# Bias of the scan step added by VectorE in its scaling pass, from a tile with the bias in all rows

### What is the reference?

```
x = x + graph_layer(layernorm(x))          # masks of 4 relations, weights, bias
h = layernorm(x)                           # 16 x 512 x 128, float32
for _ in range(30):
    h = h + 0.01 * tanh(h)
    h = h * sigmoid(h)
    h = layernorm(h, ln_w, ln_b)           # over the 128 features
    h = h @ W.T + b
x = x + h
```

### What does the change do?

VectorE scales and adds the bias in one instruction per tile (`scalar_tensor_tensor`: times rstd, plus `bias_rows`), so two instructions for chunks 1 and 3 and one for chunks 0 and 2. TensorE keeps the bias matmul only for the second tile of chunks 0 and 2, which ScalarE scales. `bias_rows` is filled once, by one matmul and one ScalarE copy ahead of the scan. TensorE's order loses two of its four bias stages, and the bias of chunk 2 moves one place forward.

```diff
     "pe": (
-        ("product", 1, 1), ("turn", 2, 1), ("bias", 0, 1), ("turn", 3, 1), ("bias", 1, 1), ("product", 2, 1),
-        ("product", 3, 1), ("turn", 0, 0), ("turn", 1, 0), ("bias", 2, 1), ("bias", 3, 1), ("product", 0, 0),
+        ("product", 1, 1), ("turn", 2, 1), ("bias", 0, 1), ("turn", 3, 1), ("product", 2, 1),
+        ("product", 3, 1), ("turn", 0, 0), ("bias", 2, 1), ("turn", 1, 0), ("product", 0, 0),
     ),
...
+H_SIGNALS = tuple(2 if c in SPLIT_CHUNKS else 1 for c in range(4))
...
+        bias_rows = sb("bias_rows", [P, D])
...
+        bias_rows_ps = psum[:, C + R - 1, 0:D]
...
+            def spread_bias():
+
+                pe.wait_ge(s_bias3, 48)
+                nc.tensor.matmul(bias_rows_ps, ones3[:, :], bias3[:, :], start=True, stop=True)\
+                    .then_inc(s_bias_rows_ps, 1)
+
             def step_bias(c, step):
 
-                pe.wait_ge(s_scaled[c], step + 1)
-                if step == 0:
-                    pe.wait_ge(s_bias3, 48)
-                if c in SPLIT_CHUNKS:
-                    nc.tensor.matmul(h_ps[c][:, 0, :], ones3[:, :], bias3[:, :],
-                                     start=False, stop=True, skip_group_check=True)
-                    pe.wait_ge(s_scaled_act[c], step + 1)
-                    nc.tensor.matmul(h_ps[c][:, 1, :], ones3[:, :], bias3[:, :],
-                                     start=False, stop=True, skip_group_check=True).then_inc(s_h[c], 1)
-                    return
-                nc.tensor.matmul(h_ps[c], ones3[:, :], bias3[:, :].unsqueeze(1).broadcast_to([P, TPC, D]),
+                pe.wait_ge(s_scaled_act[c], step + 1)
+                nc.tensor.matmul(h_ps[c][:, 1, :], ones3[:, :], bias3[:, :],
                                  start=False, stop=True, skip_group_check=True).then_inc(s_h[c], 1)
...
             for r in range(R):
                 times_weights(3, r)
+            spread_bias()
             run_scan("pe", {"turn": step_turn, "product": step_product, "bias": step_bias})
...
-                    act.wait_ge(s_h[c], step)
+                    act.wait_ge(s_h[c], H_SIGNALS[c] * step)
...
             step_silu(2, 0)
+            act.wait_ge(s_bias_rows_ps, 1)
+            nc.scalar.activation(bias_rows[:, :], bias_rows_ps, ACT.Identity).then_inc(s_bias_rows, 1)
             run_scan("act", {"tanh": step_tanh, "silu_T": step_silu_T, "silu": step_silu, "scale": step_scale})
...
                 dve.wait_ge(s_product[c], step + 1)
                 dve.wait_ge(s_rstd[c], step + 1)
-                own = slice(0, 1) if c in SPLIT_CHUNKS else slice(0, TPC)
-                nc.vector.tensor_tensor(h_ps[c][:, own], h_ps[c][:, own], over_features(rstd[:, c, own]), ALU.mult)\
-                    .then_inc(s_scaled[c], 1)
+                if step == 0:
+                    dve.wait_ge(s_bias_rows, 1)
+                for t in range(1 if c in SPLIT_CHUNKS else TPC):
+                    last = nc.vector.scalar_tensor_tensor(out=h_ps[c][:, t], in0=h_ps[c][:, t],
+                                                          scalar=rstd[:, c, t:t + 1], in1=bias_rows[:, :],
+                                                          op0=ALU.mult, op1=ALU.add)
+                last.then_inc(s_h[c], 1)
```

More of the change, by code:

```diff
@@ L161, in build @@
         s_bias3 = sem("s_bias3")
+        s_bias_rows_ps = sem("s_bias_rows_ps")
+        s_bias_rows = sem("s_bias_rows")
         s_x_biased = sem("s_x_biased")
@@ L191, in build @@
         s_product = sems("s_product", C)
-        s_scaled = sems("s_scaled", C)
         s_scaled_act = sems("s_scaled_act", C)
@@ L195, in build @@
         s_out = sem("s_out")
-        def over_features(a):
-            return a.unsqueeze(2).broadcast_to([P, a.shape[1], D])
         def chunk_of(buf, c):
@@ L623, in step_u @@
                 if step == N_ITERS:
-                    dve.wait_ge(s_h[c], N_ITERS)
+                    dve.wait_ge(s_h[c], H_SIGNALS[c] * N_ITERS)
                     nc.vector.tensor_tensor(chunk_of(x1, c), h_ps[c], chunk_of(x1, c), ALU.add)\
```

### What did one profiled run look like?

The page is one execution under the profiler, slowest core; times in us unless marked ns, Lnnn a source line. Parts: engine busy times, 40 slices in busy tenths (PEclk is TensorE's granted clock), DMA queues, the critical chain, the costliest instruction groups (busy, mean ns, idle before and its releaser), DMA issues.

```text
span 161.0 us, 3634 instructions; the slowest of 8 cores (159.9 to 161.0 us)
## 1 busy us (share of the span) xinstructions
PE 139.4 (87%) x1108; PEld 112.2 (70%) x1108; DVE 145.6 (90%) x505; ACT 138.5 (86%) x448; POOL 103.4 (64%) x193
## 2 busy tenths in 40 slices
PE   6899999789888888888898888888788899888881
PEld 2389899579767666666677767776666677777760
DVE  2799997588999999999999999999999999999993
ACT  3478235379999999999999999999999999999980
POOL 1302114636777777777777887777777777887771
PEclk9999999978999999999999999999999999999999
DMA  4993000000000000000000000000000000000003
GB/s 66 269 310 125 2 0 4 0 0 2 0 0 6 2 0 0 4 2 0 0 6 0 0 0 0 4 2 0 2 4 0 0 0 0 6 4 0 0 4 130
DMA packets 2710, 3.85 MB, mean 24 GB/s; under 512 B 385, under 2 KB 1538, under 8 KB 2690
## 3 DMA queue, kind: packets, MB, share of 16 engines
q1 hardware_dynamic: 2688, 3.61, 7.7%
q10 hardware_dynamic: 2, 0.00, 0.0%
HBM read 3.08 MB, written 0.52 MB: 22 GB/s over the span
## 4 chain that ended last, share of the span: by engine, by line
ACT 65%; PE 15%; issue 8%; DVE 4%; DMA 3%; POOL 2%; SPq 0%; POOLq 0%; DVEq 0%
ACT tanh_out L431 22%; ACT vT L448 19%; ACT v L443 13%; ACT psum L437 11%; PE psum L319 7%; PE psum L329 3%; DMA adj_in<-adj_t 3%; PE psum L354 2%; DVE psum L644 1%; POOL rstd L265 1%; POOL rstd L278 1%; PE psum L344 1%; DVE stats L490 1%; DVE h L559 1%; PE psum L370 1%
## 5 line engine op out<-in xcount | busy, mean ns | idle before, releaser
L278 POOL TENSOR_TENSOR rstd<-var,minus_half 128x2 f32<-128x2 f32 x120 | 84.1, 701 | 13.0 <-DVE var L650 5.9
L354 PE MATMUL psum<-w,vT 128*128 128x128 f32 x480 | 65.0, 279 | 0.3 <-ACT vT L448 0.3
L354 PEld LDWEIGHTS psum<-w,vT 128*128 128x128 f32 x480 | 60.1, 196 | 0.6 <-ACT vT L448 0.5
L630 DVE SCALAR_TENSOR_TENSOR u<-tanh_out,psum 128x256 f32<-128x256 f32 x116 | 47.8, 412 | 4.6 <-ACT tanh_out L431 0.7
L490 DVE BATCH_NORM_STATS2 stats<-v 128x6 f32<-128x256 f32 x120 | 50.7, 423 | 0.5 <-ACT v L443 0.5
L443 ACT ACTIVATE v<-u 128x256 f32<-128x256 f32 x120 | 49.5, 412 | 1.7 <-DVE u L630 1.7
L448 ACT ACTIVATE vT<-psum 128x256 f32<-128x256 f32 x120 | 44.9, 375 | 1.2 <-PE psum L344 1.0
L431 ACT ACTIVATE tanh_out<-psum 128x256 f32<-128x256 f32 x116 | 44.4, 383 | 0.5 <-PE psum L370 0.3
L644 DVE TENSOR_TENSOR psum<-psum,rstd 128x128 f32<-128x128 f32 x120 | 42.4, 354 | 0.5 <-POOL rstd L278 0.3
L344 PE MATMUL psum<-consts,u 128*128 128x128 f32 x240 | 42.5, 280 | 0.0
L370 PE MATMUL psum<-bias,ones 128*128 128x256 bf16 x60 | 17.1, 285 | 14.2 <-DVE psum L644 14.2
(11 more groups left out here) (47 smaller groups left out, 83.8 us busy)
## 6 DMA issues: line engine op xcount, KB each, us to landing
adj_in<-adj_t SPq DMA_DIRECT2D x8, 256.0 KB, 6.1
x<-x SPq DMA_DIRECT2D x4, 128.0 KB, 4.7
out<-x SPq DMA_DIRECT2D x4, 128.0 KB, 1.9
wg<-gnn_weight SPq DMA_DIRECT2D x1, 256.0 KB, 6.8
consts<-columns SPq DMA_DIRECT2D x1, 193.0 KB, 6.4
bias<-part SPq DMA_DIRECT2D x3, 0.2 KB, 1.7
ffn_bias<-rows ACTq DMA_DIRECT2D x1, 0.5 KB
```

What stands on the lines that cost most here:

```text
L278: nc.gpsimd.tensor_tensor(rstd[:, c], var[:, c], minus_half[:, 0:TPC], ALU.pow)\
L354: last = nc.tensor.matmul(h_ps[c][:, t, :], vT[:, c, t, :], w2[:, :], start=(own_banks or t == 0), stop=(own_banks or t == TPC - 1))
L630: nc.vector.scalar_tensor_tensor(out=u[:, c], in0=tanh_out[:, c], scalar=TANH_SHARE, in1=h0[:, c] if step == 0 else h_ps[c], op0=ALU.mult, ...
```

### How fast was the old version?

| what | value |
|---|---|
| time, median of 3 runs | 163.35 us |
| span of the profiled execution, slowest of 8 cores (its cores: 159.9 to 161.0) | 161.0 us |
| busy share PE / DVE / ACT / POOL | 87% / 90% / 86% / 64% |
| ScalarE busy in the stretch 60 to 80 us | 20.00 of 20.00 us |
| VectorE busy in the stretch 60 to 80 us | 19.36 of 20.00 us |
| granted TensorE clock in that stretch | 1.00 |
| the same tanh in successive half steps starts at | 101.68, 103.77 us |
| VectorE starts in one half step: short scale, statistics, long scale, statistics, u, var, u, short scale | 102.43, 102.64, 102.97, 103.30, 103.64, 103.96, 104.19, 104.53 us |
| ScalarE idle before the tanh at 31.85 us | 1.73 us |

### What was expected?

VectorE's own work was taken to bound the kernel: about 1.98 us per half step, +0.09 for the split, then two thirds of the scalar surcharge, about 2.16; +0.07 times 60 is +4 us, so 167.3 us, between 162 and 170.8.

### Did it help?

Slower: a run takes 5.1% more time than it did.

The changed kernel takes 171.48 us (median of 4 runs, 171.34 to 171.65) against 163.33 us before: ratio 1.051, 95% interval 1.047 to 1.055. It is 8.15 us slower, and the time lies above the stated range.

The account below looks back on a forecast made before the run.

Parts of the forecast that it names:

- The bias matmul lies on the path that sets the period, and the change removes it: In the steady scan the bias matmul sits in the 2.09 us chain; without it that chain shrinks to some 1.83.
- VectorE then decides, by the sum of its own starts: VectorE's starts in a half step sum to 2.09 us, about 1.98 of it own work, which then sets the period.
- the removed bias wait alone: VectorE's gap behind var falls from 0.23 us to 0.11 per half step, leaving about 1.98 of own work.
- Splitting the long scale into two one-tile passes costs 0.09 us: VectorE's two-tile scale becomes 2 x 0.21 us instead of 0.33, +0.09 per half step, giving 2.07.
- I take two thirds: VectorE's new passes read one scalar from a tile, not two, so two thirds of the surcharge: about 2.16 us per half step.
- The same sum without the discount: VectorE's half step with the full scalar surcharge on all three passes: 2.07 + 3 x 0.05 = 2.22 us.
- The rival, a scalar from a tile that costs nothing, about 162 us: VectorE needs 2.07 us or a little less per half step, kernel about 162 us; chance of a faster kernel 0.20.
- Filling the bias tile costs nothing: Before the scan settles, the spread matmul and its copy fall into 1.73 us of ScalarE idle time: no cost.

### Why the kernel became slower, and where the prediction missed

**Main cause.** The new pass takes its factor as one value per partition from a tile. With everything else kept and the factor a constant, the kernel took 164.26 us; with the factor from the tile it takes 171.48. So 7.2 of the 8.15 us hang on that operand. The pass lasts 352 ns with it and 292 without (medians), three times in each half step, on the engine that has just become the one nearly without slack. The remaining microsecond is the cut of the long pass into two (3.4 us lost) less what the removed bias wait gives back (2.4 us).

The whole change, in the measured times of kernels that each do a part of it:

| kernel | time | step |
|---|---|---|
| before | 163.3 us | |
| no bias matmul and no bias at all on VectorE's tiles, new TensorE order, one scaling pass per chunk | 160.9 us | -2.4 |
| the long pass cut into two tiles | 164.3 us | +3.4 |
| the factor read as a scalar from the tile | 171.3 us | +7.0 |
| the bias tile added in the same pass (the changed kernel) | 171.5 us | +0.2, within the spread of the runs |

**The bias matmul lies on the path that sets the period, and the change removes it: right.** Without it, and with nothing paid for it, the kernel ran in 160.9 us against 163.3. Before, the tanh behind the long scale started 0.33 to 0.37 behind the silu ahead of it on ScalarE; after, 0.26, so it no longer waits.

**VectorE then decides, by the sum of its own starts: right in direction, not the whole of it.** After the change VectorE shows 0.3 us of idle time between 60 and 150 us, and has 74% of the chain that ended last. But the pair of one-tile passes that replaces the long scale starts 0.38 behind the statistics ahead of it and not 0.33, as GpSimd's rstd, which it needs, comes no earlier: 1.04 passes from the start of var to the pair. So the period closes through GpSimd (var, rstd, pair, statistics, u, var: 2.23 us), and VectorE's own work is about 2.18. The prediction had no such term. It also expected that the removed bias wait alone would give back 0.11 of a 2.09 us half step. With the bias left out and one pass per chunk the half step fell only to 2.04, less than half of that; by the rows, u on VectorE and silu and tanh on ScalarE then wait for each other in turn.

**Splitting the long scale into two one-tile passes costs 0.09 us: near.** Cut in two, still with rstd as a broadcast tensor, it takes 0.40 from start to start where the long one takes 0.33, and the kernel pays 3.4 us for it, 0.06 per half step. The Trainium skill, in "Vector Engine (DVE) Microarchitecture Reference", section 5.2 (Measured stream behaviour on trn2), gives about 75 ns per instruction besides its columns; the 0.07 of this trace agrees.

**The step that failed: "I take two thirds".** The passes that normalise the rows ahead of the scan read two scalars from tiles and start 0.26 apart instead of 0.21. The prediction scaled this surcharge down to two thirds for three passes, 0.10 in all, on the reasoning that the new pass reads one scalar, not two, and so came to a half step of 2.16 (its own numbers give 2.17) and 167.3 us. No row supported that discount. The measured pass with one scalar takes 0.26 to 0.27 from start to start, as much as those with two, and 60 ns more than with a constant: 0.18 on three passes.

The same sum without the discount, written one line earlier, gave 2.22 us where the trace shows 2.23, and 2.09 to 2.22 over 60 half steps gives 171.2 us against 171.48. That it comes so close is partly luck, for its other terms were off and offset each other. VectorE's own work before was 1.93 and not 1.98, as u follows var by 0.07 where nothing is waited for and not by 0.11; the split costs 0.07 and not 0.09; the surcharge is 0.18 and not 0.15; and 0.05 of waiting for rstd had no term. 1.93 + 0.07 + 0.18 + 0.05 is 2.23. The range ended at 170.8, below what the undiscounted rows gave.

**The rival, a scalar from a tile that costs nothing, about 162 us: it did not happen.** Had it, the kernel would have stood near the 164.26 us that it took with the factor a constant, not at 162, since splitting uses up what the removed wait gives back.

**Filling the bias tile costs nothing: right.** The copy (0.28 us) sits in ScalarE's idle stretch ahead of the scan; the first tanh of the last chunk is 0.48 us later than before, and so is the tanh ahead of the copy.

On ScalarE, the Trainium skill ("ScalarE: Activation LUTs", section "What ACT_TABLE_LOAD costs") puts about 93 ns on each operand read as one value per partition. Here VectorE shows 60 ns for the same kind of operand; on ScalarE no run here varied it.

### What carries over to other kernels?

Price an instruction by rows of the same operand kinds, not of the same name or size: on short tiles a factor read from a tile cost as much as a fifth of the pass, while the second tensor it was fused with cost nothing. Count an instruction's surcharge where a closed loop of waits runs through it: here, by the rows, the surcharge of the pair moved the period and that of the single pass only filled time that VectorE would otherwise have spent waiting. When a row shows a surcharge for a close relative of the new instruction, put the undiscounted surcharge inside the range. And before moving work from an engine with slack onto a busy one, ask how much the removed wait can give back; here it was 2.4 us, too little to pay for one extra instruction per half step (3.4 us), even without the 7 us of the scalar.

### What did the runs show that was not expected?

- A scalar from a tile costs VectorE 60 ns per instruction of 128 elements (352 against 292 ns). Other sizes were not tried. The passes ahead of the scan read two such scalars, and a pair of them took 0.60 us, the pair of the new pass 0.62. Their inputs lie in different memories, so it isn't shown that a second scalar is free.
- The multiply that takes rstd as a broadcast tensor input costs none of this: 290 ns. One instruction can thus cover two tiles with different factors, and it is also the cheaper form per tile.
- With the bias wait gone and one pass per chunk, VectorE was busy 19.84 us of 20 and ScalarE 20.00 of 20, and by the rows the period was still set by the two engines' waits for each other. A busy share near one does not say that the engine's own work is the limit.
- The changed kernel shows VectorE busy 20.00 us of 20, and yet each pair of passes starts about 0.05 late, when GpSimd's rstd arrives. In the kernel with the pass cut and the bias left out, two groups of cores show the same: where u starts 0.12 behind var, the pair starts 0.37 behind the statistics; where u starts later, 0.18 behind var, rstd is there in time and the pair starts 0.34 behind them.
